# Start-up order, folding banks and the precision of the value products in a fused attention and feed-forward layer

### What does this kernel compute?

```python
# per core: x is 256 x 256; 16 heads, nope 128, rope 64, values 128, latent 64
ckv = x @ Wkva.T                       # 64 latent columns, 64 rope key columns
q   = x @ Wq.T                         # per head: q_nope (128), q_pe (64)
kv  = rms_norm(ckv[:, :64]) * w @ Wkvb.T   # per head: k_nope, v
q_pe, k_pe = rope(q_pe), rope(ckv[:, 64:])
p   = softmax(causal([q_nope, q_pe] @ [k_nope, k_pe].T * SCALE))
x   = layernorm(x + concat_heads(p @ v) @ Wo.T)
x   = layernorm(x + (silu(x @ Wg.T) * (x @ Wu.T)) @ Wd.T)
```

### What does the change do?

- Start: activations and key weights, laid out by the host, are loaded first; cos, sin and the norm weights come as one row through ScalarE's queue, VectorE works out the products of cos and sin on one partition, and one matmul spreads the row over 128 partitions. The queries' rope is so put wholly on the keys, which VectorE applies after the key product; the matmuls that folded rope into the key weights are gone. 28 dummy matmuls replace 15.
- Folds of pairs 0 and 1 use two PSUM banks; fold_b(s+1) stands in turn s of the loop, fold_b(0) behind scores(1).
- Values: fp32 matmuls for each head, 64 output partitions each, instead of four fp32r matmuls over both heads; the split of the probabilities, the copy and add of the two halves of the result are gone. ScalarE copies the transposed probabilities of head 0, VectorE those of head 1.
- The feed-forward weights are split in other turns of the loop, and the loads follow another order.

```diff
-B_PAIR = {0: 2, 2: 3, 4: 4, 5: 5, 6: 6, 7: 7}
 PROJECTED = {NP - 2: [0, 1], NP - 1: [2]}
+SPLIT_IN = [[], [0], [1], [2], [3], [4], [5, 6], [7]]
...
+            return (s_ps[0] if s == NP - 2 else o_bank)[:, 0:S]
+        def fold_bank(s):
+            return s_ps[0] if s == 1 else a_ps
+        def fold_of_ps(s):
+            return fold_bank(s)[:, 0:NC * P].rearrange("p (c h l) -> p c h l", c=NC, h=2)
...
-            sp.dma_start(cs[:, :], cos_sin).then_inc(cs_loaded, 16)
-            sp.dma_start(wkva_raw[:, :], wkva).then_inc(wkva_loaded, 16)
-            load_a(0)
+            sp.dma_start(wkvat[:, :, :], wkva).then_inc(wkva_loaded, 16)
             sp.dma_start(xt[:, :, :], xt_in).then_inc(xt_loaded, 16)
-            load_a(1)
-            sp.dma_start(normw[:, :], norm_w.rearrange("(a n) -> a n", a=1).partition_broadcast(P))\
-                .then_inc(normw_loaded, 16)
-            load_a(2)
+            for s in range(A_SLOTS):
+                load_a(s)
             load_b(0)
-            load_a(3)
             load_b(1)
             load_a(4)
             load_f(0)
             load_a(5)
             load_b(2)
             load_a(6)
+            load_f(1)
             load_b(3)
-            load_f(1)
             load_a(7)
+            load_b(4)
             sp.dma_start(x_res[:, :, :], x.rearrange("(t p) c -> p t c", p=P)).then_inc(x_loaded, 16)
             load_f(2)
-            for s in range(B_SLOTS + 1, NP):
-                load_b(s)
-            for i in range(F_SLOTS, NL + ND):
-                load_f(i)
+            load_b(5)
+            load_b(6)
+            load_f(3)
+            load_b(7)
+            load_f(4)
+            load_f(5)
...
-                if s >= 1:
-                    pe.wait_ge(a_lo_ready, s)
+                if s >= 2:
+                    pe.wait_ge(a_lo_ready, 1 if s == 2 else s)
                 for c in range(NC):
                     for h in range(2):
                         at = (c * 2 + h) * LORA
-                        last = nc.tensor.matmul(a_ps[:, at:at + LORA],
+                        last = nc.tensor.matmul(fold_bank(s)[:, at:at + LORA],
...
             def values(s):
                 for h in range(2):
-                    pe.wait_ge(pt_lo_ready[h], s + 1)
-                if s == 0:
-                    pe.wait_ge(c_lo_ready, 1)
-                elif s == NP - 2:
+                    pe.wait_ge(pt_ready[h], s + 1)
+                if s == NP - 2:
                     pe.wait_ge(max_ready[0], NP)
-                else:
-                    pe.wait_ge(o_sum_ready, min(s, NP - 2))
+                elif s >= 1:
+                    pe.wait_ge(o_lo_ready, min(s, NP - 2))
                 for k in range(NT):
                     cols = slice(0, S) if k == 0 else slice(S, CAUSAL)
-                    for pt in (pt_hi, pt_lo):
-                        last = nc.tensor.matmul(o_of_ps(s)[:, :, k * P:S], c_parts[:, k, :, :], pt[:, :, cols],
-                                                start=(k == 0 and pt is pt_hi), stop=(k == NT - 1 and pt is pt_lo))
+                    for h in range(2):
+                        last = nc.tensor.matmul(o_of_ps(s)[h * LORA:(h + 1) * LORA, k * P:S], ckv[:, k, 0:LORA],
+                                                pt[:, h, cols], start=(k == 0), stop=(k == NT - 1))
                 last.then_inc(o_done, 1)
...
             pe.wait_ge(warm_ready, 1)
-            keep_busy(11, t_ps[0])
-            pe.wait_ge(rope_ready, 1)
-            nc.tensor.matmul(rope_ps[:, 0:P], rope[:, :], rope[:, :], start=True, stop=True).then_inc(rope_done, 1)
-            keep_busy(4, t_ps[0])
-            pe.wait_ge(kfold_ready, 1)
+            keep_busy(14, t_ps[0])
+            pe.wait_ge(line_ready, 1)
+            nc.tensor.matmul(spread_ps[:, 0:LINE - AT_NORM], ones[:, :], line[:, AT_NORM:], start=True, stop=True)\
+                .then_inc(spread_done, 1)
+            keep_busy(14, t_ps[0])
             pe.wait_ge(wkva_loaded, 16)
-            for c in range(NC):
-                last = nc.tensor.matmul(wkva_ps[:, c * P:(c + 1) * P], wkva_raw[:, c * P:(c + 1) * P], kfold[:, :],
-                                        start=True, stop=True)
-            last.then_inc(wkva_done, 1)
-            fold_a(0)
-            pe.wait_ge(wkvat_ready, 1)
             pe.wait_ge(xt_loaded, 16)
             for t in range(NT):
                 for c in range(NC):
                     last = nc.tensor.matmul(ckv_ps[:, t * P:(t + 1) * P], xt[:, c, t * P:(t + 1) * P], wkvat[:, c, :],
                                             start=(c == 0), stop=(c == NC - 1))
             last.then_inc(ckv_done, 1)
+            fold_a(0)
+            fold_a(1)
             queries(0)
-            fold_a(1)
             pe.wait_ge(c_ready, 1)
             pe.wait_ge(ident_ready, 1)
             for t in range(NT):
                 last = nc.tensor.transpose(kt_ps[:, t * P:(t + 1) * P], ckv[:, t, :], ident[:, :])
             last.then_inc(kt_done, 1)
-            fold_b(0)
+            queries(1)
             fold_a(2)
-            queries(1)
             pe.wait_ge(kt_lo_ready, 1)
             scores(0)
+            queries(2)
             fold_a(3)
             scores(1)
-            queries(2)
+            fold_b(0)
             for s in range(NP):
                 transposes(s)
-                if s == 0:
-                    fold_b(1)
                 if s + 2 < NP:
                     scores(s + 2)
                 if s + 3 < NP:
                     queries(s + 3)
                 if s + 4 < NP:
                     fold_a(s + 4)
-                if s in B_PAIR:
-                    fold_b(B_PAIR[s])
+                if s + 1 < NP:
+                    fold_b(s + 1)
...
+            def pt_copy(s):
+                act.wait_ge(t_done[0], s + 1)
+                copy(pt[:, 0, :], t_ps[0][:, 0:CAUSAL]).then_inc(pt_ready[0], 1)
+            def o_high(s):
                 act.wait_ge(o_done, s + 1)
-                if s >= 1:
-                    act.wait_ge(o_sum_ready, s)
-                copy(o_low[:, :, :], o_of_ps(s)[LORA:P, :, :]).then_inc(o_low_ready, 1)
+                copy(o_hi[:, s, :], o_of_ps(s)).then_inc(o_hi_ready, 1)
...
+            act.dma_start(line[:, 0:AT_SAME], line_in).then_inc(line_loaded, 16)
             act.wait_ge(xt_loaded, 16)
             copy(xt_hi[:, :, :], xt[:, :, :]).then_inc(xt_hi_ready, 1)
-            fold_hi(0)
             act.wait_ge(ckv_done, 1)
             for t in range(NT):
                 last = nc.scalar.activation(squares[:, t, :], ckv_ps[:, t * P:t * P + LORA], ACT.Square,
                                             accum_out=ssq[:, t:t + 1])
             last.then_inc(ssq_ready, 1)
-            copy(ckv[:, :, LORA:P], ckv_ps[:, 0:NT * P].rearrange("p (t d) -> p t d", t=NT)[:, :, LORA:P])\
+            copy(k_raw[:, :, :], ckv_ps[:, 0:NT * P].rearrange("p (t d) -> p t d", t=NT)[:, :, LORA:P])\
                 .then_inc(ckv_ready, 1)
+            fold_hi(0)
+            fold_hi(1)
             q_parts(0)
-            fold_hi(1)
             act.wait_ge(kt_done, 1)
             copy(kt[:, :], kt_ps[:, 0:P])
             copy(kt_hi[:, :], kt_ps[:, 0:S]).then_inc(kt_hi_ready, 1)
-            b_high(0)
+            q_parts(1)
             fold_hi(2)
-            q_parts(1)
             for h in range(2):
                 exps(0, h)
+            q_parts(2)
             fold_hi(3)
-            exps(1, 0)
-            q_parts(2)
-            exps(1, 1)
+            for h in range(2):
+                exps(1, h)
+            b_high(0)
             for s in range(NP):
-                for h in range(2):
-                    pt_high(s, h)
+                pt_copy(s)
                 if s >= 1:
-                    o_low_half(s - 1)
-                else:
-                    b_high(1)
-                if s < NP - 3:
-                    gate_up_high(s)
+                    o_high(s - 1)
+                for j in SPLIT_IN[s]:
+                    gate_up_high(j)
+                if s + 2 < NP:
                     for h in range(2):
                         exps(s + 2, h)
+                if s + 3 < NP:
                     q_parts(s + 3)
-                    if s + 4 < NP:
-                        fold_hi(s + 4)
...
+                if s + 4 < NP:
+                    fold_hi(s + 4)
+                if s + 1 < NP:
+                    b_high(s + 1)
+            o_high(NP - 1)
...
-            def pt_low(s, h):
-                dve.wait_ge(pt_hi_ready[h], s + 1)
...
+            def pt_copy(s):
+                dve.wait_ge(t_done[1], s + 1)
+                nc.vector.tensor_copy(pt[:, 1, :], t_ps[1][:, 0:CAUSAL]).then_inc(pt_ready[1], 1)
+            def o_low(s):
+                dve.wait_ge(o_hi_ready, s + 1)
+                low(o_lo[:, s, :], o_of_ps(s), o_hi[:, s, :]).then_inc(o_lo_ready, 1)
...
-            nc.vector.memset(rope[:, :], 0.0).then_inc(rope_chain, 1)
-            dve.wait_ge(cs_loaded, 16)
...
```

(189 more changed lines are left out.)

31 lines of the change are left out of this document (removed).

### Where does the old version spend its time?

How to read it: one execution, slowest core, us unless ns; L and a number is a source line. 1 busy time by engine, 2 the same in 40 slices (tenths; PEclk the granted TensorE clock), 3 DMA queues, 4 the chain that set the end, 5 groups by cost and what they waited for, 6 DMA issues and landing times.

```text
span 93.9 us, 1830 instructions; the slowest of 8 cores (87.8 to 93.9 us)
## 1 busy us (share of the span) xinstructions
PE 84.3 (90%) x601; PEld 76.2 (81%) x601; DVE 58.7 (62%) x199; ACT 51.0 (54%) x156; POOL 46.1 (49%) x89
## 2 busy tenths in 40 slices
PE   4967991999999999999999999999989999999920
PEld 5856980699979899997999777779976999999910
DVE  1220424111677879897889897899475389884360
ACT  5002333112979979997999987968103254561000
POOL 6104077000388590989958497663259993000220
PEclk9999588556999999999999999999999999999999
DMA  0797289998916991002300187160000000000003
GB/s 0 99 228 236 49 270 280 353 305 297 396 51 201 253 326 36 7 0 21 119 0 0 19 317 248 23 209 0 0 7 0 0 0 3 0 0 7 0 0 112
DMA packets 4249, 10.50 MB, mean 112 GB/s; under 512 B 656, under 2 KB 1296, under 8 KB 4240
## 3 DMA queue, kind: packets, MB, share of 16 engines
q1 hardware_dynamic: 4240, 10.39, 36.2%
HBM read 10.13 MB, written 0.26 MB: 111 GB/s over the span
## 4 chain that ended last, share of the span: by engine, by line
PE 67%; DMA 13%; DVE 6%; SPq 4%; ACT 4%; issue 3%; POOL 1%; POOLq 1%
DMA wb_raw<-wb_dram 13%; PE o_ps L322 6%; PE a_ps L269 6%; PE b_ps L332 5%; PE t_ps L305 5%; PE s_ps L294 4%; PE q_ps L255 3%; PE q_ps L254 3%; PE q_ps L253 3%; ACT prob L473 3%; PE s_ps L440 2%; PE t_ps L440 2%; PE s_ps L445 2%; PE t_ps L445 2%; PE o_ps L253 2%
## 5 line engine op out<-in xcount | busy, mean ns | idle before, releaser
L765 POOL TENSOR_SCALAR prob<-prob,rrow 128x128 f32<-128x128 f32 (+1 forms) x32 | 13.6, 444 | 11.0 <-DVE rrow L594 11.0
L473 ACT ACTIVATE prob<-prob,nmax 128x128 f32<-128x128 f32 (+1 forms) x32 | 14.2, 445 | 2.1 <-DVE nmax L587 2.1
L587 DVE CUSTOM_DVE_ANT_0 prob<-s_ps,mask 128x128 f32<-128x128 f32 (+1 forms) x32 | 10.0, 351 | 2.7 <-PE s_ps L255 2.7
L269 PEld LDWEIGHTS a_ps<-wa_raw 128*128 128x128 f32 x64 | 8.6, 209 | 2.1 <-DMA wa_raw<-wa_dram 1.3
L269 PE MATMUL a_ps<-wa_raw 128*128 128x64 f32 x64 | 9.1, 289 | 1.1 <-DMA wa_raw<-wa_dram 1.1
L570 DVE TENSOR_TENSOR pt_lo<-t_ps,pt_hi 128x384 fp32r<-128x384 f32 x16 | 8.7, 555 | 1.9 <-ACT pt_hi L458 1.3
L778 POOL TENSOR_TENSOR rstd<-vareps,mhalf 128x1 f32<-128x1 f32 x4 | 2.2, 551 | 14.7 <-DVE vareps L628 14.7
L744 POOL TENSOR_SCALAR o_hi<-o_sum 128x256 fp32r<-128x256 f32 x7 | 4.8, 688 | 8.6 <-DVE o_sum L606 8.6
L253 PE MATMUL q_ps<-xt_hi,a_hi 128*128 128x256 f32 x28 | 8.4, 300 | 0.0
L254 PE MATMUL q_ps<-xt_lo,a_hi 128*128 128x256 f32 x28 | 8.3, 295 | 0.0
L458 ACT ACTIVATE pt_hi<-t_ps 128x384 fp32r<-128x384 f32 x16 | 7.0, 486 | 2.3 <-PE t_ps L305 1.9
(11 more groups left out here) (153 smaller groups left out, 261.7 us busy)
## 6 DMA issues: line engine op xcount, KB each, us to landing
wa_raw<-wa_dram SPq DMA_DIRECT2D x8, 448.0 KB, 8.7
ff_raw<-wff_dram SPq DMA_DIRECT2D x6, 512.0 KB, 6.0
wb_raw<-wb_dram SPq DMA_DIRECT2D x8, 320.0 KB, 6.7
xt<-xt_dram SPq DMA_DIRECT2D x1, 256.0 KB, 6.3
x_res<-x_dram SPq DMA_DIRECT2D x1, 256.0 KB, 3.4
out_dram<-y SPq DMA_DIRECT2D x2, 128.0 KB, 1.7
wkva_raw<-wkva_dram SPq DMA_DIRECT2D x1, 128.0 KB, 3.3
normw<-norm_w_dram SPq DMA_DIRECT2D x1, 32.0 KB, 10.1
```

The costliest lines, as they stand in the source:

```text
L269: last = nc.tensor.matmul(a_ps[:, at:at + LORA], wa_raw[:, s % A_SLOTS, h * HID + c * P:h * HID + (c + 1) * P], wa_raw[:, s % A_SLOTS, WA_ ...
L473: last = nc.scalar.activation(prob[:, i, h, cols], prob[:, i, h, cols], ACT.Exp, bias=nmax[:, i, h, t:t + 1], scale=-1.0, accum_out=rowsum ...
L587: last = nc.vector.tensor_tensor_reduce(out=prob[:, i, h, cols], in0=s_ps[h][:, cols], in1=mask[:, (1 - t) * P:2 * P], scale=-SCALE, scala ...
L765: last = nc.gpsimd.tensor_scalar(prob[:, i, h, cols], prob[:, i, h, cols], rrow[:, i, h, t:t + 1], 1.0, ALU.mult, ALU.mult)
```

### How long did it take before?

| | |
|---|---|
| median time | 95.27 us |
| the profiled execution | 95.73 us, span 93.9 us on the slowest core (core 4) |
| spans of the cores | 87.8 to 93.9 us |
| mean granted TensorE clock | 0.946 (core 4) to 1.000 (core 2, 87.8 us) |
| busy: PE, weight loads, DVE, ACT, POOL | 90%, 81%, 62%, 54%, 49% |
| DMA | 10.50 MB, mean 112 GB/s |

### What was expected?

TensorE was taken to bound the kernel from 20 us on, starving before. Start terms of 1.4, 1.4 and 1.5 us (4.3) plus about 0.5 in waits and loop end gave 4.8 us: 90.5 us, range 87.0 to 94.0.

### What happened to the run time?

New time over old: 0.9483, so faster.

The changed kernel takes 90.26 us (89.95 to 90.33) against 95.27 us (94.98 to 95.34): ratio 0.9483, interval 0.9437 to 0.9528. The spans of the eight cores, 87.8 to 93.9 us before, are now 86.0 to 88.5 us. The fastest core gained little (87.8 to 86.0); the slowest gained 5.4. In some executions the cores of one die run at a lower granted clock and take some per cent longer; a ratio with an interval leaves these executions out, a median does not.

What follows compares the result with a forecast made beforehand.

Steps and rivals of the forecast that it cites:

- the wait of 11.85 us: Start: DMA wait for the output weights of pair 0, ending at 16.41 us, 2.08 MB into the loads.
- the new order of loads and folds: Start: third fold of A needs only 1.73 MB, so it comes 1.1 to 1.7 us earlier, say 1.4.
- a group of queries moved ahead of the wait: Start: one query group of pair 1, twelve matmuls of 0.12 us, moves ahead of the wait: 1.4 us.
- the two terms: Start: earlier third fold of A, 1.4 us, and one query group moved ahead of the wait, 1.4 us.
- The clock, forecast at 1.5 us: Start, 16.41 to 22.10 us: denser work returns part of the clock; 5.7 us would be some 3.1, counted as 1.5.
- The prediction's caution: Start: latency of the first softmax, 5.4 us from 23.02 to 28.39, may show in place of the clock gain.
- Values in fp32 by halves: Loop: halves overlap as in the fold of B, so values take 0.87 us against 0.78 to 0.94: no change.
- The 0.87 us forecast for a pair: Loop, values: 1.5 times the 0.58 us of the fold of B, whose halves overlap.
- waits and the end of the loop: Loop and its end: less work on the other engines gains about 0.5 us beside a full PE.
- The rival: Loop and start: value halves don't overlap (3.6 us more), clock stays low, earlier start returns 1.5 us: 97.4 us; slower 0.09.

### Why was the prediction right, and where its sum was wrong?

**The total.** 90.5 us was forecast, in a range of 87.0 to 94.0, and 90.26 us measured. The place was right too: the start, ahead of the loop. The reasons were largely not, and that the sum came so near is luck: 2.8 us of its 4.8 are worth about nothing, and the 3.1 to 3.9 us of a stalled read are not in it.

**The main cause.** The kernel before read one row of 256 B of norm weights 128 times, once for each partition, with the weights that TensorE needed next queued behind it. On three of its eight cores this read held up the loads: from 8 to 12 us core 4 moved 148 and 71 GB/s with its DMA engines 0.43 and 0.40 busy, where core 2 moved 182 and 347. TensorE then sat idle for 1.99 us, ran on at the half clock until about 22.6 us, and entered the loop at 26.9 us against 20.9 us on core 2; the slowest core is the time. The kernel before with those weights as 128 rows in memory, same bytes and same packets, and nothing else changed, took 91.85 us beside 95.75, 3.9 us by the medians and 3.1 by the ratio, of the 5.0 us gained. With 28 dummy matmuls as well it took 89.89 us beside 95.35, the whole gain and slightly more. The changed kernel has no such stall on any core: from 8 to 12 us none moves less than 260 GB/s in a microsecond. It no longer has the read, but a like read put into it did not bring the stall back, so which part of the change prevents it is not shown.

**The step that failed: the wait of 11.85 us read as a queue of bytes.** The output weights landed 11.85 us after their load was issued, and the prediction took that for time in which bytes ahead of them were moved. So it priced the new order of loads and folds at 1.4 us for 0.35 MB less ahead, by the rate, and at 1.4 us for a group of queries moved ahead of the wait. With the fold of output weights and its load put back at their early place, the changed kernel took 90.56 us, 0.3 more. The old order, with the norm weights in 128 rows and 28 dummies, took 89.89. Once the stall is gone the two terms, 2.8 us of a sum of 4.8, are worth about nothing on the slowest core. The warning stood in the profile of before: from 10 to 15 us core 4 moved 203 GB/s with its DMA engines 0.71 busy, at a time when it waited for a load. Engines that are idle while loads are outstanding are not short of bandwidth.

**The clock, forecast at 1.5 us.** Right in kind, near in size by luck. The prediction took the low clock from 16.41 us on for the mark of a sparse start and counted 1.5 of the 2.6 us that it cost. But it followed the stall: from the fold of output weights to the first score the same matmuls took 5.5 us on core 4 (16.41 to 21.90) and 3.0 us on core 2 of the same kernel (13.24 to 16.25). The prediction's caution, that the first softmax would take part of the gain back, came out: in the changed kernel the chain of waits runs through ScalarE and VectorE from 16.46 to 28.21 us. A denser start gives something of its own: with 15 dummies in place of 28 the changed kernel took 91.48 us, so they give 1.2 us; in the kernel before without the stall they give about 2.0 (91.85 to 89.89, on two chips). But they give nothing while the stall is there: the kernel before with 28 dummies alone took 95.78 us, since a wait of 2.50 us lost the pace again, and the fold behind it took 1.93 us instead of 1.00. The Trainium skill says under "HAM oscillation — how this bites in real kernels" of "TensorE: Matmul & The Clock Gate" that a wait on a DMA between two pieces of work can throttle the array again, so that the next piece starts cold; these rows agree. Not every wait did so: a core of the changed kernel, with early fold and added read, waited 1.43 us and ran on at full pace.

**Values in fp32 by halves, forecast as no change.** Right: the two halves overlap, 0.65 us a pair against 0.78 to 0.94. The 0.87 us forecast for a pair was too much, but the transposes behind the values take 0.81 instead of 0.65 us, and loop and tail together went from 67.0 to 66.7 us on the slowest core: 0.3 us where 0.5 were forecast for waits and the end of the loop. The rival, halves one after the other at 1.3 us a pair and 97.4 us in all, is refuted by the 0.65.

**Left open.** Why the read stalls some cores deeply and others not, and why a like read added to the changed kernel never did in the traces: with it alone the kernel took 90.35 us, with it and the early fold 90.63 us, and no core fell below 66 GB/s in a microsecond after 6 us. That read took its 256 B from another tensor, and other loads stood ahead of it; no run tells the two apart. The share of the new order in the changed kernel's safety from stalls was not shown. With the fold moved late in the kernel before, the time fell by 1.2% (0.6 to 1.8%) in spite of new waits of 0.8 and 1.2 us, so the order may hide part of a stall.

### What carries over to other kernels?

When the slowest of several cores sets the time, lay it beside the fastest, stretch by stretch, before pricing a change; here the two differed by 6 us, all of it ahead of the loop. A DMA wait with the DMA engines under half busy asks for the transfer that stalls, not for fewer bytes: look at small packets and at reads of one address ahead of the awaited load. Dummy matmuls paid nothing here while a wait of more than 2 us stood behind them.

### What did the runs show of the hardware?

- In the kernel before, a broadcast read, 128 packets of 256 B from one address, dropped core 4's loads to 71 GB/s for 2 us (49 GB/s on core 3 with 28 dummies); with the same packets from 128 addresses core 7, the slowest, moved 294 to 321 GB/s in the same stretches. In the changed kernel a like read did no such thing. The Trainium skill explains slow small packets by a fixed cost for each ("DMA: Bandwidth & Descriptors", "Why small descriptors are slow (HBM only)"); such a cost shows here, 15 to 18 ns for a packet of 256 B against 140 ns for one of 3584 B (14 to 17 against 26 bytes per ns), but it does not explain the stall: by these rows 128 packets at 18 ns on 16 engines are 0.14 us, an estimate.
- The granted clock of the profile can say 1.00 while TensorE still runs at half pace: from 10 to 14 us core 7 of the kernel with 128 rows shows 1.00, and its matmuls of 256 columns start every 0.21 us from 11.5 to 13.4 us, the spacing that core 4 of before shows at granted 0.50. Read the spacing of equal matmuls as well.
- In the first 3.35 us of TensorE's work in the changed kernel 14 dummies take 0.24 us each. The pace rose to 0.12 us for 256 columns at 5.2 us on two cores and between 8.7 and 10.2 us on the six others, from the same program and with next to no gap before; the two took 86.0 and 86.1 us, the six 87.8 to 88.5.
